# Byte casts and one-hot copies on ScalarE, half of the late scalings on GpSimd, in a fused graph layer

### What is the reference?

```python
x_i, x_j = x[dst], x[src]
h = relu(concatenate([x_i, x_j, edge_attr], axis=1) @ W1 + b1)   # 128 -> 128
msg = h @ W2 + b2                                                # 128 -> 48
out = layernorm(x + segment_sum(msg, dst, num_segments=100000))  # over 48 features
```

### What does the change do?

- The cast of the low bytes of `x` moves from GpSimd to ScalarE, one step ahead of its use.
- ScalarE copies the turned one-hots as 32-bit integers, 192 words instead of 384 bf16 values.
- GpSimd gathers 16 groups ahead instead of 4, and does the last multiplication of the layer norm (`scale`) for the odd groups from number 21 on (34 of 88); VectorE does the others.
- `total` and `rstd` get 8 slots instead of 2, and `invert` no longer waits for a slot.
- The orders of stages on TensorE, ScalarE and VectorE change; the selection on TensorE waits for the one-hots block by block.

```diff
-LEAD = 4
+LEAD = 16
+POOL_FROM = 20
...
-        total = sb("total", [P, SMALL, SUPER * J])
+        total = sb("total", [P, BODY, SUPER * J])
...
-        rstd = sb("rstd", [P, SMALL, SUPER * J])
+        rstd = sb("rstd", [P, BODY, SUPER * J])
...
+        def by_pool(g):
+
+            return g >= POOL_FROM and g % 2 == 1
...
@@ GpSimd
-            def cast_bytes(g):
...
+            def scale(g):
+
+                n, blocks, jj = shape_of(g)
+                v, m = g % BODY, blocks * jj
+                pool.wait_ge(rstd_ready, g + 1)
+                y = by_node(ys, g, v)
+                pool.tensor_tensor(y, y, rstd[0:n, v, 0:m].unsqueeze(2).broadcast_to([n, m, D]), ALU.mult).then_inc(pool_normed, 1)
...
             for g in range(NS):
-                for gathered in range(gathered, tiles_for(g + LEAD)):
-                    gather_xsrc(gathered)
+                for t in range(gathered, tiles_for(g + LEAD)):
+                    gather_xsrc(t)
                 gathered = tiles_for(g + LEAD)
-                cast_bytes(g)
+                if by_pool(g):
+                    scale(g)
...
@@ TensorE
                 pe.wait_ge(x_cast, g + 1)
-                pe.wait_ge(onehot_t_ready, first_block(g) + blocks)
                 for k in range(blocks):
+                    pe.wait_ge(onehot_t_ready, first_block(g) + k + 1)
...
-            walk(((0, fetch_xdst), (2, sums), (0, turn_cat), (-1, turn_onehots), (1, messages), (-1, turn_last_onehot),
-                  (0, hidden)))
+            walk(((0, fetch_xdst), (2, sums), (1, messages), (0, turn_cat), (-1, turn_onehots), (0, hidden),
+                  (-1, turn_last_onehot)))
...
@@ ScalarE
-                act.activation(onehot_t[0:n, v % SMALL, k, 0:jj * P], onehot_ps[k % 2][0:n, 0:jj * P],
+                act.activation(onehot_t[0:n, v % SMALL, k, 0:jj * P].bitcast(I32), onehot_ps[k % 2][0:n, 0:jj * P].bitcast(I32),
                                ACT.Copy).then_inc(onehot_t_ready, 1)
...
+            def cast_bytes(g, r, v):
+
+                n, blocks, jj = shape_of(g)
+                m = blocks * jj * D
+                act.wait_ge(x_in[v // PAIR], x_landed(g))
+                if g >= CAST_SLOTS:
+                    act.wait_ge(xdst_done, g - CAST_SLOTS + 1)
+                low = flat_of(xs, g, v).bitcast(U8).rearrange("p (m c) -> p m c", c=4)[:, :, 0:PIECES]
+                act.activation(x_bytes[0:n, g % CAST_SLOTS, 0:m * PIECES].rearrange("p (m c) -> p m c", c=PIECES),
+                               low, ACT.Copy).then_inc(x_cast, 1)
...
-            walk(((1, relu), (0, place_xdst), (3, square), (0, copy_cat), (-1, copy_onehots), (1, copy_msg), (-1, copy_last_onehot),
-                  (3, root)))
+            walk(((1, relu), (0, place_xdst), (3, root), (-1, cast_bytes), (1, copy_msg), (0, copy_cat), (-1, copy_onehots),
+                  (2, square), (-1, copy_last_onehot)))
...
@@ VectorE
-                if g >= SMALL:
-                    dve.wait_ge(normed, g - SMALL + 1)
-                dve.reciprocal(rstd[0:n, t, 0:m], std[0:n, t, 0:m]).then_inc(rstd_ready, 1)
+                dve.reciprocal(rstd[0:n, v, 0:m], std[0:n, v % SMALL, 0:m]).then_inc(rstd_ready, 1)
...
-            walk(((2, add_sums), (0, total_x), (3, total_squares), (0, centre), (1, less_high_msg), (-2, first_onehot),
-                  (1, less_middle_msg), (-2, second_onehot), (3, invert), (-2, third_onehot), (3, scale)))
+            walk(((3, total_squares), (-2, first_onehot), (0, total_x), (2, add_sums), (3, invert), (3, scale),
+                  (-2, second_onehot), (1, less_high_msg), (-2, third_onehot), (1, less_middle_msg), (0, centre)))
```

More of the change, by code:

```diff
@@ L601, in gnn_resnorm_kernel @@
         normed = sem("normed")
+        pool_normed = sem("pool_normed")
         def load_ends(eng, i, table, done):
@@ L632, in walk, with wait_normed @@
                         stage(t - k, *divmod(t - k, BODY))
+        def by_pool(g):
+            return g >= POOL_FROM and g % 2 == 1
+        def wait_normed(eng, g):
+            by_other = len([k for k in range(g) if by_pool(k)])
+            eng.wait_ge(normed, g - by_other)
+            if by_other:
+                eng.wait_ge(pool_normed, by_other)
         def dram_rows(table, g, supers=1):
@@ L782, in store @@
                 supers = 1 if last else PAIR
-                sp.wait_ge(normed, g + supers)
+                wait_normed(sp, g + supers)
                 sp.dma_start(dram_rows(out, g, supers), sbuf_rows(ys, g, v, supers)).then_inc(y_out[v // PAIR], 16)
@@ L852, in _ @@
             with pool.If(needed > 0):
-                pool.wait_ge(normed, NS)
+                wait_normed(pool, NS)
                 general_engine["gpsimd"](pool)
@@ L1154, in total_x @@
                 dve.wait_ge(x_in[v // PAIR], x_landed(g))
-                dve.tensor_reduce(total[0:n, v % SMALL, 0:blocks * jj], by_node(xs, g, v), AX_X, ALU.add).then_inc(totalled, 1)
+                dve.tensor_reduce(total[0:n, v, 0:blocks * jj], by_node(xs, g, v), AX_X, ALU.add).then_inc(totalled, 1)
             def centre(g, r, v):
@@ L1164, in centre @@
                 dve.scalar_tensor_tensor(out=by_node(ys, g, v),
-                                         in0=total[0:n, v % SMALL, 0:m].unsqueeze(2).broadcast_to([n, m, D]),
+                                         in0=total[0:n, v, 0:m].unsqueeze(2).broadcast_to([n, m, D]),
                                          scalar=-1.0 / D, in1=by_node(xs, g, v), op0=ALU.mult, op1=ALU.add).then_inc(centred, 1)
@@ L1218, in invert @@
                 n, blocks, jj = shape_of(g)
-                t, m = v % SMALL, blocks * jj
+                m = blocks * jj
                 dve.wait_ge(std_ready, g + 1)
-                if g >= SMALL:
-                    dve.wait_ge(normed, g - SMALL + 1)
-                dve.reciprocal(rstd[0:n, t, 0:m], std[0:n, t, 0:m]).then_inc(rstd_ready, 1)
+                dve.reciprocal(rstd[0:n, v, 0:m], std[0:n, v % SMALL, 0:m]).then_inc(rstd_ready, 1)
             def scale(g, r, v):
+                if by_pool(g):
+                    return
                 n, blocks, jj = shape_of(g)
-                t, m = v % SMALL, blocks * jj
+                m = blocks * jj
                 dve.wait_ge(rstd_ready, g + 1)
                 y = by_node(ys, g, v)
-                dve.tensor_tensor(y, y, rstd[0:n, t, 0:m].unsqueeze(2).broadcast_to([n, m, D]), ALU.mult).then_inc(normed, 1)
-            walk(((2, add_sums), (0, total_x), (3, total_squares), (0, centre), (1, less_high_msg), (-2, first_onehot),
-                  (1, less_middle_msg), (-2, second_onehot), (3, invert), (-2, third_onehot), (3, scale)))
+                dve.tensor_tensor(y, y, rstd[0:n, v, 0:m].unsqueeze(2).broadcast_to([n, m, D]), ALU.mult).then_inc(normed, 1)
+            walk(((3, total_squares), (-2, first_onehot), (0, total_x), (2, add_sums), (3, invert), (3, scale),
+                  (-2, second_onehot), (1, less_high_msg), (-2, third_onehot), (1, less_middle_msg), (0, centre)))
             dve.wait_ge(general_done, 1)
```

### Where does the old version spend its time?

The page is one execution under the profiler, slowest core; times in us unless marked ns, Lnnn a source line. Parts: engine busy times, 40 slices in busy tenths (PEclk is TensorE's granted clock), DMA queues, the critical chain, the costliest instruction groups (busy, mean ns, idle before and its releaser), DMA issues.

```text
span 431.9 us, 15841 instructions
## 1 busy us (share of the span) xinstructions
PE 358.3 (83%) x5756; PEld 288.1 (67%) x5756; DVE 402.9 (93%) x1030; ACT 321.2 (74%) x879; POOL 287.3 (67%) x298
## 2 busy tenths in 40 slices
PE   3039899888798998998988898888998997978992
PEld 2026777766676776786766677777876775767771
DVE  6728999998999999999999999999999989999995
ACT  1026888787678887888878788788887987878882
POOL 6786877767767877768685786777787577643100
PEclk9999999999999999999999999999999999999996
DMA  7346568768588877967876877796686687767313
GB/s 156 65 73 130 122 130 221 159 143 165 143 193 188 167 158 172 223 150 153 187 167 154 187 152 155 169 217 153 148 175 163 156 188 160 159 164 193 91 44 101
DMA packets 164946, 66.87 MB, mean 155 GB/s; under 512 B 94525, under 2 KB 164866, under 8 KB 164866
## 3 DMA queue, kind: packets, MB, share of 16 engines
q1 hardware_dynamic: 153706, 59.62, 59.0%
q0 software_dynamic: 6272, 4.83, 8.3%
q10 hardware_dynamic: 4888, 1.38, 1.5%
HBM read 38.46 MB, written 27.33 MB: 152 GB/s over the span
## 4 chain that ended last, share of the span: by engine, by line
DVE 51%; issue 17%; POOL 14%; PE 7%; DMA 6%; SPq 3%; ACT 0%; ACTq 0%; DVEq 0%; POOLq 0%
POOL rows L824 11%; DVE onehot L1197 8%; DVE total L1155 7%; DVE ys L1172 7%; DVE ys L1231 7%; DVE msg_rest L1178 6%; DVE sq_total L1215 6%; DVE ys L1164 5%; DVE msg_low L1185 4%; DMA out_dram<-ys 4%; POOL x_bytes L839 3%; DMA rows<-in_x_dram,src_cols 2%; PE bank L913 2%; DVE rstd L1223 2%; SPq L763 2%
## 5 line engine op out<-in xcount | busy, mean ns | idle before, releaser
L824 POOL DMA_INDIRECT rows<-in_x_dram,src_cols x196 | 199.2, 1016 | 50.5 <-issue 46.4
L1004 ACT ACTIVATE onehot_t<-bank 128x384 bf16<-128x384 bf16 (+1 forms) x261 | 119.9, 497 | 26.0 <-PE bank L930 25.8
L839 POOL CAST x_bytes<-xs 128x864 bf16<-128x864 uint8 (+1 forms) x88 | 85.6, 974 | 67.6 <-DMA xs<-in_x_dram 60.7
L1197 DVE TENSOR_SCALAR onehot<-node_of,cat 128x384 bf16<-128x384 f16 x260 | 107.0, 414 | 9.9 <-DMA cat<-edge_table 9.9
L913 PE MATMUL bank<-msg,onehot 128*128 128x48 bf16 (+1 forms) x782 | 69.9, 185 | 37.5 <-DVE msg_low L1185 34.6
L913 PEld LDWEIGHTS bank<-msg,onehot 128*128 128x128 bf16 (+1 forms) x782 | 61.4, 96 | 44.4 <-DVE msg_low L1185 41.2
L930 PE MATMUL bank<-ident_b,onehot 128*128 128x128 bf16 (+1 forms) x782 | 74.3, 223 | 19.1 <-DVE onehot L1197 18.1
L895 PEld LDWEIGHTS bank<-xs,onehot_t 128*128 128x128 bf16 (+1 forms) x782 | 55.4, 96 | 50.7 <-issue 43.2
L992 ACT ACTIVATE cat_t<-bank 128x384 f32<-128x384 f32 (+1 forms) x88 | 42.8, 486 | 53.6 <-PE bank L924 53.5
L967 PE MATMUL bank<-cat_t,w 128*128 128x384 f32 (+1 forms) x176 | 76.2, 515 | 0.0
L960 PE MATMUL bank<-w2c,hid_t 128*128 128x48 f32 x522 | 71.4, 273 | 0.0
(11 more groups left out here) (102 smaller groups left out, 614.1 us busy)
## 6 DMA issues: line engine op xcount, KB each, us to landing
out_dram<-ys SPq DMA_DIRECT2D x43, 432.0 KB
xs<-in_x_dram SPq DMA_DIRECT2D x41, 432.0 KB, 4.3
cat<-edge_table SPq DMA_DIRECT2D x261, 40.5 KB
edge_table<-rows SPq DMA_DIRECT2D x65, 121.5 KB, 2.9
rows<-in_x_dram,src_cols POOLq DMA_INDIRECT x196
rows<-in_edge_attr_dram SPq DMA_DIRECT2D x28, 96.0 KB
xs<-in_x_dram ACTq DMA_DIRECT2D x2, 432.0 KB, 5.7
rows<-in_edge_attr_dram ACTq DMA_DIRECT2D x1, 384.0 KB, 4.3
```

The costliest lines, as they stand in the source:

```text
L824: pool.indirect_dma_start(rows[:, t, 0:D], None, x[:, :], bass.IndirectOffsetOnAxis(ap=src_cols[:, t:t + 1], axis=0)).then_inc(xsrc_in[s], 16)
L839: pool.tensor_copy(x_bytes[0:n, g % CAST_SLOTS, 0:m * PIECES].rearrange("p (m c) -> p m c", c=PIECES), low).then_inc(x_cast, 1)
L1004: act.activation(onehot_t[0:n, v % SMALL, k, 0:jj * P], onehot_ps[k % 2][0:n, 0:jj * P], ACT.Copy).then_inc(onehot_t_ready, 1)
L1197: made = dve.tensor_scalar(onehot[:, v, k, 0:n * jj], nodes[:, 0:n * jj], float((first_block(g) + k) * BLOCK), cat[:, v, k, P:P + 1], ALU. ...
```

### What were the times without the change?

| | |
|---|---|
| time, median of 3 runs | 432.73 us (430.08 to 434.11) |
| the profiled execution's time | 433.63 us |
| its span | 431.9 us |
| mean granted TensorE clock | 0.987 |
| TensorE matmul busy | 358.3 us (83%) |
| VectorE busy | 402.9 us (93%) |
| ScalarE busy | 321.2 us (74%) |
| GpSimd busy | 287.3 us (67%) |
| the chain that ended last, by engine | DVE 51%, issue 17%, POOL 14%, PE 7%, DMA 6% |

### What was expected?

VectorE was taken to bound the kernel at 4.44 us a group; about 4.15 us, limited by ScalarE, saves 0.29 us, 25 us over 88 groups, less filling, draining and the first 20 groups: 409 us, range 395 to 426.

### Did it help?

New time over old: 0.9634, so faster.

| | before | after |
|---|---|---|
| median of 4 runs each, on one chip | 431.4 us | 416.07 us (414.63 to 416.77) |
| ratio | | 0.9634, 95% interval 0.9571 to 0.9698 |
| profiled execution, its span | 433.63 us, 431.9 us | 416.77 us, 414.6 us |

The kernel became faster by 3.7%, 15 us. The page of the kernel after: busy time of each engine, and the chain that ended last, by engine.

What follows compares the result with a forecast made beforehand.

Steps and rivals of the forecast that it cites:

- VectorE bounded the kernel before, and the casts stretched its ops: Steady part: VectorE is busy for all of 40 us; the centring op averages 0.765 us while GpSimd works, 0.525 us at the end.
- The size of that stretching: VectorE's ops beside GpSimd's cast: about half of such stretching, over several ops, should go, 0.2 to 0.3 us a group.
- the centring op's own stretch: VectorE's centring op: 0.765 us while GpSimd works against 0.525 us at the end, with some short shapes in that mean.
- Every second scaling on GpSimd: From the 21st group on, 34 of 88 scalings of 0.609 us leave VectorE's queue, 0.3 us a group.
- A pitch of about 4.15 us: Time per group after the change, instead of 4.44 us: ScalarE takes over the limit at about 4.1 us, TensorE needs 4.07 us.
- The estimates of ScalarE's ops: On ScalarE, the added cast takes about 0.85 us a group and three one-hot copies save 0.43 us.
- The part of the sum that was missing: Whole kernel: filling, draining and the first 20 groups take back some of the 25 us saved, with no size given.
- The strongest way to the other side: ScalarE's byte cast runs at 1.5 us, a group takes 4.75 us, the kernel about 455 us; slower by over 1%: 0.09.

### Why was the prediction right, and where its sum was off?

The forecast was 409 us in a range of 395 to 426 us, with a faster kernel as by far the likeliest case; the kernel takes 416.07 us. The main cause of the gain is the byte cast that left GpSimd. With the cast put back on GpSimd and everything else of the change but GpSimd's scalings and the long gather lead kept, the kernel took 447.37 us, and with the cast on ScalarE 415.85 us on the same occasion, where the kernel before took 440.74 us. The cast's move to ScalarE and the 32-bit copies alone, put into the kernel before, gave 0.9489 of its time (0.9412 to 0.9567).

*VectorE bounded the kernel before, and the casts stretched its ops: right.* A cast of the same shape that was added on GpSimd, from and to spare tiles and with nobody waiting for it, took the kernel from 0.9429 to 1.0323 of the time before; the scaling op on VectorE went from 609 to 1101 ns. So it is not the dependence on the cast bytes but the cast's presence that costs. The Trainium skill, "SBUF — State Buffer", section "Who interferes with whom", says that a VectorE instruction with two SBUF inputs contends with a GpSimd instruction that reads SBUF; its section "Summary: rules for kernel authors" says that the second one to issue then blocks until the first finishes. The trace agrees on who contends: the scaling, with both inputs in SBUF, started at 304.90 us beside a cast of 0.91 us that started at 304.91 us, and took 1.39 us, ending after the cast, while the sum whose first input is a PSUM bank kept 0.59 us beside casts. Starts 0.01 us apart don't tell which of the two was issued first.

*The size of that stretching, forecast as 0.2 to 0.3 us a group, was too small.* The ops that were stretched most beside the centring op are the one-hots and the first split of the message (`msg_rest`). In 120-360 us of the kernel before they have

```profile
L1197 DVE TENSOR_SCALAR onehot<-node_of,cat 128x384 bf16<-128x384 f16 x162 | 64.1, 395 | 0.0
L1178 DVE TENSOR_TENSOR msg_rest<-msg 128x144 f32<-128x144 f32 x54 | 23.5, 435 | 0.7 <-ACT msg L999 0.7
```

and in 160-360 us of the changed kernel with all scalings on VectorE

```profile
L1219 DVE TENSOR_SCALAR onehot<-node_of,cat 128x384 bf16<-128x384 f16 x141 | 49.8, 353 | 3.0 <-DMA cat<-edge_table 2.8
L1186 DVE SCALAR_TENSOR_TENSOR ys<-total,xs 128x432 f32<-128x432 f32 x47 | 28.2, 600 | 0.3 <-DMA out_dram<-ys 0.3
L1200 DVE TENSOR_TENSOR msg_rest<-msg 128x144 f32<-128x144 f32 x47 | 14.2, 301 | 0.0
```

Per group, the one-hots lost 3 x (395 - 353) = 126 ns, the centring op 765 - 600 = 165 ns and the split 435 - 301 = 134 ns: 0.42 us in all. With the cast's move and the 32-bit copies alone, VectorE's order untouched, the one-hots go to 301 ns, and it is 0.58 us. The forecast had the centring op's own stretch (0.24 us) too large, since the 525 ns at the end held short shapes, and counted about half of such a stretch over several ops.

*Every second scaling on GpSimd, forecast to free 0.3 us a group on VectorE: the step that failed.* It bought nothing that the runs can tell. With no scaling on GpSimd the kernel took 415.85 us (0.9429 of the kernel before), with the scalings of the last 8 groups alone put back on VectorE 415.63 us (0.9404, the intervals overlap), and VectorE had idle time left in both. It even gives most of its relief back: the split of the message takes 528 ns on average where GpSimd scales every second group and 301 ns where it doesn't, 0.23 us a group against the 0.30 us that left the queue.

*A pitch of about 4.15 us, set by ScalarE at 4.1 us and TensorE at 4.07 us: right in size (4.20 us measured), but not for the reason given, and so in part by luck.* The estimates of ScalarE's ops were near: the cast took 922 ns (0.85 us forecast) and the three copies saved 3 x 168 = 0.50 us (0.43 forecast). But ScalarE is busy for 37.51 of 40 us, 3.9 us a group and not 4.1, and TensorE for 37.40, also 3.9 us: neither is full at 4.20 us. Making ScalarE's copies 0.5 us longer again raised the pitch to 4.36 us only, with ScalarE then busy for 40.00 of 40 us. What the sum left out is a wait between the two engines. TensorE's first layer in the kernel after, in two neighbouring groups:

```profile
300.74 0.91 PE L978 MATMUL bank<-cat_t,w 128*128 128x384 f32 x2 [0.25 <-ACT cat_t L1003]
...
304.93 0.91 PE L978 MATMUL bank<-cat_t,w 128*128 128x384 f32 x2 [0.24 <-ACT cat_t L1003]
```

and in the last groups of the kernel with the cast on GpSimd, where GpSimd is almost done and ScalarE has no cast to do:

```profile
418.63 0.91 PE L980 MATMUL bank<-cat_t,w 128*128 128x384 f32 x2 [0.24 <-ACT cat_t L1005]
...
422.83 0.91 PE L980 MATMUL bank<-cat_t,w 128*128 128x384 f32 x2 [0.25 <-ACT cat_t L1005]
```

The same 4.19 to 4.20 us and the same wait of 0.24 us for the copy of cat_t, with much or with little work on ScalarE. In the kernel before, near its end, the old order of TensorE ran without such a wait:

```profile
403.50 0.86 PE L967 MATMUL bank<-cat_t,w 128*128 128x384 f32 x2
...
407.51 0.86 PE L967 MATMUL bank<-cat_t,w 128*128 128x384 f32 x2
```

Its pitch there is 4.01 us, as for 25 of the 64 groups from 20 to 84. But the new order alone isn't to blame: with the cast's move and the 32-bit copies put into the kernel before, the orders else left as they were, the late groups take 4.20 us too, and there TensorE waits for a one-hot copy of ScalarE, 0.26 us a group (in 320-380 us; in total, times, longest):

```profile
PE bank L919 <- ACT onehot_t L993: 3.7, 14, 0.3
```

So after the change a group costs TensorE's own work and one wait for a copy by ScalarE, and the old order has such a wait as well once the cast is on ScalarE. This is read from the traces; no kernel was run that closes that wait, and which of the two engines it would pay to relieve is not shown.

*The part of the sum that was missing is the end.* At group 84 the new kernel was 22.1 us ahead, close to the forecast of 23.7 us for the whole, but its span is 17.3 us shorter only. The change gives the last scaling to GpSimd, and from its end to the end of the span it is 9.4 us; with the last scalings back on VectorE it is 3.9 us. What stands there is a DRAIN of GpSimd at the end of its program, 8.07 us long, from 406.3 to 414.4 us, while every other engine is at its end by 408.1 us. The trace of the kernel before has it too, 8.08 us long, but from 406.6 us on and so hidden, since GpSimd's last op was then a cast some 26 us before the end of the span. The rows given for the forecast don't show it, and the sum had no term for it.

*The strongest way to the other side,* a ScalarE cast of 1.5 us, didn't come: it takes 0.92 us.

### What carries over to other kernels?

When VectorE is full, look at what GpSimd does beside it before counting VectorE's own ops: a cast of 0.9 us a group on GpSimd for which nobody waited cost this kernel some 40 us (1.0323 against 0.9429 of the kernel before), and ScalarE, which had idle time, did the same cast without stretching VectorE's ops. When the limit goes to another engine, stop relieving the old one: the scalings moved to GpSimd bought nothing that could be measured. And the engine that does the last op is worth a look, since its own ending then stands at the end of the kernel: here GpSimd's 8 us DRAIN, which costs nothing where GpSimd has its last op some 10 us before the others.

### What was unexpected of the hardware?

- From the end of the last op on GpSimd to the end of the span it took 9.4 us, in the two kernels that end on GpSimd; after a last op on VectorE 3.6 to 4.2 us. Of the 9.4 us, 8.07 are GpSimd's DRAIN at the end of the program; the DRAINs of the other engines took 0.01 to 0.08 us. What it does in that time the profile doesn't show.
- In the new orders gathers beside VectorE stretch the one-hots (391 ns while GpSimd gathers, 313 ns when the gathers are over, in the kernel with no scaling on GpSimd) but hardly the scaling (611 and 608 ns); the casts stretch the scaling (1101 ns). In the old orders, with the cast on ScalarE, the one-hots take 303 ns while GpSimd gathers; why they are spared there is open.
- ScalarE copies pairs of one-hot bf16 values as 32-bit integers in 331 ns instead of 499, two thirds of the time for half the elements.
